# Feed-forward front row by row inside the self attention's output projection, with weights ahead in 16 buffers, 16-bit exponent masks and four rounded pairs of room

## The chip, the cores and the metric

The program runs on one core of one Trainium2 chip. TensorE multiplies, VectorE (DVE in the rows) and ScalarE (ACT) work element by element, GpSimd (POOL) helps, and SyncE (SP) issues the transfers between the chip's main memory and the on-chip tiles. The engines have separate instruction streams and wait for one another by semaphores. The metric is the device time of one execution in microseconds. The granted clock is the share of TensorE's full speed that the chip allowed in a stretch.

## The reference

The block updates x, 4 batches of 128 rows with 1024 columns, three times:

```python
x = x + _L0_xattn_ref(_layernorm(x, axis=-1), ctx_512, ...)
x = x + _L0_attn_ref(_layernorm(x, axis=-1), L0_attn_w_qkv, L0_attn_w_o)
x = x + _L0_ffn_ref(_layernorm(x, axis=-1), L0_ffn_w_fc, L0_ffn_w_proj)
```

The feed-forward part, to which nearly all of the change belongs, works on numbers rounded to an 8-bit float, with one scale for a whole tensor:

```python
def _fp8_matmul(x2d, w):
    scale_x = jnp.maximum(jnp.max(jnp.abs(x2d)) / FP8_MAX, 1e-06)
    scale_w = jnp.maximum(jnp.max(jnp.abs(w)) / FP8_MAX, 1e-06)
    x8 = (x2d / scale_x).astype(jnp.float8_e4m3fn)
    w8 = (w / scale_w).astype(jnp.float8_e4m3fn)
    out = jnp.matmul(x8.astype(x2d.dtype), w8.astype(x2d.dtype).T)
    return out * (scale_x * scale_w)
h = _fp8_matmul(x2d, w_fc)
h = jnp.square(jax.nn.relu(h))
out = _fp8_matmul(h, w_proj)
```

So the first product needs the largest absolute value of all normalised rows before anything can be rounded, and the second needs the largest hidden value, hence the whole first product.

## The kernel before

The token rows lie in four groups b = 0 to 3 of 128 ("row b" from here on), tokens on the partitions and 1024 columns behind each other. One Block (`middle`) holds the cross attention's output projection, the self attention and the self attention's output projection; the next Block (`mlp`) holds the feed-forward part. All engines meet at a barrier between two Blocks. Within a Block every engine's order is the order of the code; where a stage ends on one engine, the next stage's instructions follow.

`output_projection` sums 16 heads for all four rows in 8 banks, two for a row, with three matmuls for each product of split numbers. The last four heads are ordered by rows (`last_tiles`, L1198), so that row 0 is complete first, then rows 1, 2 and 3; `rows_summed` counts them. `row_added` (L1165) on VectorE adds a row's two banks to x in the tile q_lat. `layer_norm` (tag n3) then takes statistics row by row and normalises rows in pairs: aggregates, the square root on ScalarE (L156), one Newton step, and a pass of 1024 columns for each row on VectorE (L147), into xn, which lies in the tile heads.

In `mlp` TensorE turns all 32 squares of xn (L1729), ScalarE copies them into xt (L1788), VectorE finds the largest absolute value per partition in one pass over 4096 columns (L1841), TensorE spreads it to all partitions (`spread_max`, L1724), and VectorE works out the scale. Rounding takes five passes for a tile: ScalarE writes the number in steps of a grid (`ml_lift`, L1791) and scaled (`ml_scaled`, L1792); VectorE masks the lifted number down to its exponent (L1831), then adds (L1835) and subtracts (L1837) it. x8 is the result for the first product, h8 (`ml_h` in the rows) for the second.

The first product has 32 weight tiles of 128 x 1024 in 16-bit floats; the weights were rounded earlier in the program and stored in memory (ffn8). They come through 8 buffers: a tile's successor is asked for when its product is finished (L1698, one queue on SP). The first eight tiles are multiplied slice by slice as x8 appears (L1739), the other 24 one by one (L1748), each into one of 8 banks. VectorE empties a bank by the largest value and the scaled relu (L1854, L1855), ScalarE squares it into h (L1805). The second product has 32 tiles too: tile t of h8 (128 x 512) against a weight tile, 8 matmuls into all 8 banks (L1756). Hidden tiles are rounded in pairs of 1024 columns, the first pair as two singles, into two buffers; `proj_done` frees a buffer. The last four tiles go row by row, after all rounding (`h8_ready` = 32), and VectorE adds each finished row to x (L1888), which SP stores.

## Time and profile before

| | |
|---|---|
| median of 3 runs | 1697.29 us (1692.32 to 1698.78) |
| profiled execution | 1699.46 us |
| its span, first to last instruction | 1697.7 us |
| TensorE busy | 1595.9 us (94%) |
| VectorE busy | 1125.0 us (66%) |
| ScalarE busy | 829.1 us (49%) |
| GpSimd busy | 312.9 us (18%) |
| mean granted clock of TensorE | 0.977 |
| end of the last row's sum in the self attention | 1545.0 us |
| first product of the feed-forward part | 1561.69 to 1621.2 us |
| second product | 1627.77 to 1693.8 us |

A share of busy time is a mean over stages that differ: the last two lines and the one above them make the tail in which the stages follow one another. The page's slices show TensorE at 9 tenths or more nearly everywhere and lower near the end. A matmul's time in the rows contains its way through the array, so back-to-back matmuls start closer together than their own duration.

### The profile page before, as it was taken

The page shows a single profiled execution, that of the slowest core. Times are in us where ns is not written, and L with a number is a line of the kernel's source. Part 1 is how long each engine was busy: PE and PEld are TensorE (multiplying, and loading weights), DVE is VectorE, ACT ScalarE, POOL GpSimd, SP SyncE. Part 2 cuts the span into 40 slices and gives each one's busy share as a digit, 9 for nine tenths or more (in the row PEclk, how much of TensorE's full clock was granted, in tenths as well). Part 3 has the DMA queues.
Part 4 walks back from the last instruction along what each step waited for, and adds up shares of the span by engine and source line. Part 5 has one row for each costly group of instructions (what it writes and reads, how often), then busy time and mean ns, then how long its engine had stood idle before and what let it go on. Part 6 is the DMA issues. An engine that isn't in the chain of part 4 may idle for free. (4 is left out here: it accounts for less than half of the span.)

```text
span 1697.7 us, 26809 instructions
## 1 busy us (share of the span) xinstructions
PE 1595.9 (94%) x9548; PEld 1302.1 (77%) x9548; DVE 1125.0 (66%) x1880; ACT 829.1 (49%) x1394; POOL 312.9 (18%) x164
## 2 busy tenths in 40 slices
PE   7988999989999989999899998998999999997988
PEld 6976888868888777888688887887788788785433
DVE  4126776776776678777777776557766566647887
ACT  2124545453545456666657565335555555333353
POOL 0600500002400007000000001543333344340000
PEclk9998999999999999999999999999999999998999
DMA  8611423323323223122122222434454454321543
GB/s 330 215 38 49 156 82 95 100 71 128 102 76 105 72 78 124 66 75 75 49 64 81 65 85 87 156 105 136 158 199 162 149 188 145 100 86 50 160 116 121
DMA packets 65554, 191.00 MB, mean 113 GB/s; under 512 B 7232, under 2 KB 11456, under 8 KB 64704
## 3 DMA queue, kind: packets, MB, share of 16 engines
q1 hardware_dynamic: 65472, 189.89, 34.2%
q8 instruction: 54, 0.88, 0.2%
q14 instruction: 28, 0.23, 0.0%
HBM read 170.98 MB, written 18.87 MB: 112 GB/s over the span
## 5 line engine op out<-in xcount | busy, mean ns | idle before, releaser
L66 PE MATMUL bank<-xa_kn,xa_pt_hi 128*128 128x256 f32 x1024 | 301.9, 295 | 0.0
L68 PE MATMUL bank<-xa_kn,xa_pt_lo 128*128 128x256 f32 x1024 | 290.3, 284 | 0.0
L67 PE MATMUL bank<-xa_kn,xa_pt_hi 128*128 128x256 f32 x1024 | 290.2, 283 | 0.0
L934 DVE TENSOR_TENSOR xa_pt_lo<-bank,xa_pt_hi 128x512 fp32r<-128x512 f32 x256 | 173.7, 689 | 109.8 <-ACT xa_pt_hi L790 105.6
L790 ACT CAST xa_pt_hi<-bank 128x512 fp32r<-128x512 f32 x256 | 147.5, 592 | 143.9 <-PE bank L627 142.5
L66 PEld LDWEIGHTS bank<-xa_kn,xa_pt_hi 128*128 128x128 f32 x1024 | 195.8, 191 | 14.9 <-issue 11.2
L67 PEld LDWEIGHTS bank<-xa_kn,xa_pt_hi 128*128 128x128 f32 x1024 | 196.3, 192 | 4.0
L68 PEld LDWEIGHTS bank<-xa_kn,xa_pt_lo 128*128 128x128 f32 x1024 | 195.7, 191 | 0.0
L786 ACT CAST xa_kr_hi<-bank 128x512 fp32r<-128x512 f32 x128 | 75.1, 587 | 218.1 <-PE bank L68 218.1
L1136 POOL TENSOR_TENSOR op_w_lo<-op_w,op_w_hi 128x1024 fp32r<-128x1024 f32 x32 | 78.2, 2449 | 490.0 <-ACT op_w_hi L1111 490.0
L917 DVE TENSOR_SCALAR_CACHE_REDUCE xa_probs<-bank 128x512 f32<-128x512 f32 x256 | 165.4, 684 | 2.4 <-PE bank L655 2.4
L66 PE MATMUL bank<-xt_hi,sa_w_hi 128*128 128x512 f32 (+1 forms) x408 | 164.5, 403 | 0.9 <-DVE xt_lo L199 0.6
L627 PE MATMUL bank<-ident,xa_probs 128*128 128x128 f32 x1024 | 152.1, 278 | 7.5 <-DVE xa_pt_lo L934 3.7
L68 PE MATMUL bank<-xt_hi,sa_w_lo 128*128 128x512 f32 (+1 forms) x408 | 156.0, 382 | 0.0
L67 PE MATMUL bank<-xt_lo,sa_w_hi 128*128 128x512 f32 (+1 forms) x408 | 156.0, 382 | 0.0
L1347 POOL TENSOR_TENSOR sa_w_lo<-sa_w,sa_w_hi 128x1024 fp32r<-128x1024 f32 x48 | 118.5, 2472 | 161.2 <-ACT sa_w_hi L1431 161.2
L795 ACT ACTIVATE xa_probs<-xa_probs,xa_neg_max 128x2048 f32<-128x2048 f32 x64 | 128.4, 2007 | 31.5 <-DVE xa_neg_max L924 31.5
L910 DVE TENSOR_TENSOR xa_kr_lo<-bank,xa_kr_hi 128x512 fp32r<-128x512 f32 x128 | 88.5, 691 | 76.5 <-ACT xa_kr_hi L786 76.5
L66 PE MATMUL bank<-kt_hi,xa_wkr_hi 128*128 128x512 f32 x256 | 116.7, 456 | 20.3 <-DVE xa_wkr_lo L901 6.8
L627 PEld LDWEIGHTS bank<-ident,xa_probs 128*128 128x128 f32 x1024 | 120.9, 144 | 10.4 <-DVE xa_pt_lo L934 5.2
L243 POOL TENSOR_TENSOR rope_tmp<-rope_kv,rope_sin 128x512 f32<-128x512 f32 x16 | 19.9, 1242 | 559.9 <-DMA rope_kv<-in_ctx 559.0
L1152 DVE TENSOR_TENSOR op_s<-heads,op_s 128x512 fp32r<-128x512 f32 x32 | 73.2, 2298 | 70.0 <-ACT op_s L1115 70.0
(158 smaller groups left out, 3250.3 us busy)
## 6 DMA issues: line engine op xcount, KB each, us to landing
xa_w_tile<-in_ffn SPq DMA_DIRECT2D x96, 512.0 KB, 3.6
sa_w<-in_wqkv SPq DMA_DIRECT2D x48, 512.0 KB, 5.2
sa_f_raw<-in_ffn SPq DMA_DIRECT2D x32, 512.0 KB, 4.3
ml_w<-ffn SPq DMA_DIRECT2D x64, 256.0 KB, 2.7
qp_wlat<-in_wlat SPq DMA_DIRECT2D x16, 576.0 KB, 6.0
qp_wq<-in_wq SPq DMA_DIRECT2D x16, 512.0 KB, 4.7
rope_kv<-in_ctx SPq DMA_DIRECT2D x4, 2048.0 KB, 10.4
xa_wkv<-in_wkv SPq DMA_DIRECT2D x32, 256.0 KB, 2.6
```

Source lines behind the costliest of these rows:

```text
L66: pe.matmul(out, w_hi, m_hi, start=first, stop=False)
L67: pe.matmul(out, w_hi, m_lo, start=False, stop=False)
L68: return pe.matmul(out, w_lo, m_hi, start=False, stop=last)
L627: mm = pe.transpose(t_bank[c % 2][:, t * P:(t + 1) * P], probs[i][:, col:col + P], mem.ident[:, :])
L786: act.copy(kr_hi[c % 2][:, :], k_bank[:, :]).then_inc(kr_hi_ready, 1)
L790: act.copy(pt_hi[:, c * QT:(c + 1) * QT, :], t_bank[c % 2][:, :].rearrange("p (t s) -> p t s", s=S)).then_inc(pt_hi_ready, 1)
L795: act.activation(probs[i][:, :], probs[i][:, :], ACT.Exp, bias=neg_max[i][:, 0:1], scale=1.0, accum_out=total[i][:, 0:1]).then_inc(exp_don ...
L910: dve.tensor_tensor(kr_lo[c % 2][:, :], k_bank[:, :], kr_hi[c % 2][:, :].bitcast(F32), ALU.subtract).then_inc(kr_lo_ready, 1)
L917: ins = dve.tensor_scalar(probs[i][:, c * W:(c + 1) * W], s_bank[i][:, :], 1.0, None, ALU.mult, ALU.max, accum_out=cmax[i][:, c:c + 1])
L934: dve.tensor_tensor(pt_lo[:, rows, :], t_bank[c % 2][:, :].rearrange("p (t s) -> p t s", s=S), pt_hi[:, rows, :].bitcast(F32), ALU.subtrac ...
L1136: pool.tensor_tensor(w_lo[u][:, :], w[u % 2][:, :], w_hi[u][:, :].bitcast(F32), ALU.subtract)\
L1347: pool.tensor_tensor(w_lo[i][:, :], w[i][:, :], w_hi[i][:, :].bitcast(F32), ALU.subtract)\
```

## The change

- *Front row by row.* A new stage, `hidden_front`, replaces n3 and the turn at the start of `mlp`. It stands in `middle`. VectorE handles rows 0 and 1 together, then row 2, then row 3, and ScalarE writes the normalised rows 0, 1 and 2 (x times rstd plus a shift); row 3 is written by VectorE in halves. The largest value is taken in two parts. TensorE turns row 0 between rows 2 and 3 of the last heads, row 1 in the middle of row 3, and rows 2 and 3 behind it. In the last row the two column halves are summed one after the other (`last_halves`), and each is added when it is there. ScalarE's eight copies into xt follow the last square root.
- *Weights ahead.* 16 buffers for weight tiles; the first eight are loaded from SP behind the self attention's output weights, the other eight when `mlp` starts. TensorE's two products are written out without loops.
- *16-bit masks.* `ml_lift` is a 16-bit float tile, and the mask works on 16-bit words.
- *Four rounded pairs of room.* h8 has four buffers instead of two. The first rounded single is cut into 128 and 384 columns, with a semaphore of its own.
- *Smaller ones.* The row maximum of the hidden values is taken ahead of the last activation, and the very last row's halves of the second product are finished one after the other. The cross attention's projection, which shares the code, gets the halves of its last row too.

```diff
+EXPONENT_BITS_16, HALF_BIT_16 = 0x7F80, 0x0040
...
-    def tensor(pe, turn):
+    def last_halves(pe, t, heads):
...
+        for n in range(2):
+            cols = slice(n * W, (n + 1) * W)
+            for u in heads:
+                mm = product(pe, mem.bank[2 * t + n][:, :], s[u][:, 0, tok], s[u][:, 1, tok],
+                             w_hi[u][:, cols], w_lo[u][:, cols], False, u == NS - 1)
+            mm.then_inc(rows_summed, 1)
...
+    def tensor(pe, turns):
...
         last_tiles(pe, 2, range(NS))
...
+        turns[0](pe)
         last_tiles(pe, 3, (0, 1))
...
+        turns[1](pe)
+        last_halves(pe, 3, (2, 3))
...
+def hidden_front(mem, own, x, xn, ffn8_dram):
...
+    groups = ((0, 1), (2,), (3,))
+    last = B - 1
+
+    def sync(sp, projected):
+
+        sp.wait_ge(projected, 3 * H)
+        for u in range(8):
+            sp.dma_start(w8[u][:, :].bitcast(F32), ffn8_dram[u, :, :]).then_inc(w_in[u], 16)
...
+        row(0)
+        row(1)
+        normalise(0)
+        row(2)
+        normalise(1)
+        dve.wait_ge(ready, 2)
+        sizes(0, 2)
+        last_row()
+        normalise(2)
+        for n in range(2):
+            cols = slice(n * W, (n + 1) * W)
+            dve.tensor_scalar(xn[:, last, cols], x[:, last, cols], moments[:, last, 0:1], rstd[:, last:last + 1],
+                              ALU.subtract, ALU.mult).then_inc(last_ready, 1)
+        dve.wait_ge(last_ready, 2)
+        link(sizes(2, 4))
+        dve.tensor_reduce(largest[:, :], row_max[:, :], AX_X, ALU.max).then_inc(maxed, 1)
...
+        root(0)
+        row(0)
+        row(1)
+        root(1)
+        row(2)
+        root(2)
+        for b in range(B):
+            copies(b)
...
-                self_out.tensor(pe, None)
+                self_out.tensor(pe, [front.turn(0), front.turn(1)])
+                front.turn(2)(pe)
+                front.turn(3)(pe)
...
-                for u in range(NS):
-                    load(u, u)
-                with sp.Fori(1, NG + 1) as j:
-                    for u in range(NS):
-                        sp.wait_ge(fc_summed, NS * j + u - NS + 1)
-                        load(NS * j + u, u)
...
+                for u in range(8, NW8):
+                    load(u, u)
+                with sp.Fori(1, 3) as j:
+                    for u in range(NW8):
+                        sp.wait_ge(fc_summed, NW8 * j + u - NW8 + 1)
+                        load(NW8 * j + u, u)
...
+                for t in range(1, FT - 4):
+                    pe.wait_ge(w_in[t % NW8], 16 * (3 + t // NW8))
+                    pe.wait_ge(h8_ready, 2 * (t // 2) + 2)
+                    proj(t, range(B), range(2), False, False).then_inc(proj_done, 1)
...
                 pe.wait_ge(h8_ready, FT)
...
+                for b in range(B - 1):
+                    for t in range(FT - 4, FT):
+                        mm = proj(t, (b,), range(2), False, t == FT - 1)
+                    mm.then_inc(row_done, 1)
+                for n in range(2):
+                    for t in range(FT - 4, FT):
+                        mm = proj(t, (B - 1,), (n,), False, t == FT - 1)
                     mm.then_inc(row_done, 1)
...
-                    bits = lifted.bitcast(U32)
+                    bits = lifted.bitcast(U16)
...
-                    for v in range(2):
-                        dve.wait_ge(proj_done, 4 * j + 2 * v - 2)
-                        hidden(2 * j + v + DT + 1, lift[v][:, :, :], scaled[v][:, :, :], h8[v][:, :, :], 2)
...
+                    for v in range(NH):
+                        dve.wait_ge(proj_done, 2 * NH * j + 2 * v - 2 * NH + 2)
+                        round_(lift[v % 2][:, :, :], scaled[v % 2][:, :, :], h8[v][:, :, :], NH * j + v + DT + 2,
+                               h8_ready, 2)
```

The order of instructions shows three places. First TensorE before, at the end of the self attention's output projection (`op_w`, `op_s`) and the start of `mlp`; `ident,heads` are the turns of xn:

```order
L68 MATMUL bank<-op_w_hi,op_s 128x512
L1592 UNCONDITIONAL_BRANCH
L1717 UNCONDITIONAL_BRANCH [waits barrier_Pool_Activation_PE_DVE_SP_release]
L1729 MATMUL bank<-ident,heads 128x128 x32
L1724 MATMUL bank<-ident,ml_row_max 128x128 [waits ml_xt,ml_scales0]
```

and now:

```order
L69 MATMUL bank<-op_w_hi,op_s 128x512
L1723 MATMUL bank<-ident,heads 128x128 [waits n3_ready]
L1723 MATMUL bank<-ident,heads 128x128 x7
L1723 MATMUL bank<-ident,heads 128x128 [waits n3_last_ready]
L1723 MATMUL bank<-ident,heads 128x128 x3
L1723 MATMUL bank<-ident,heads 128x128 [waits n3_last_ready]
L1723 MATMUL bank<-ident,heads 128x128 x3
L1753 UNCONDITIONAL_BRANCH
L1882 UNCONDITIONAL_BRANCH [waits barrier_Pool_Activation_PE_DVE_SP_release]
L1887 MATMUL bank<-ident,n_largest 128x128 [waits n3_maxed,n3_xt]
```

The 32 turns behind the barrier are now in front of it, in groups that wait for a row each; 16 more of them stand further up, inside row 3's matmuls. The first instruction behind the barrier is the spread of the largest value.

Next VectorE before, from the end of the last pair's normalisation (`n_rstd`, `heads` is xn) to the scale:

```order
L145 TENSOR_TENSOR n_rstd<-n_rstd,n_newton 128x2 [waits n3_step1]
L147 TENSOR_SCALAR heads<-q_lat,n_moments,n_rstd 128x1024 [waits n3_step1]
L147 TENSOR_SCALAR heads<-q_lat,n_moments,n_rstd 128x1024
L1592 UNCONDITIONAL_BRANCH
L1819 UNCONDITIONAL_BRANCH [waits barrier_Pool_Activation_PE_DVE_SP_release]
L1841 TENSOR_REDUCE ml_row_max<-heads 128x1
L1844 TENSOR_REDUCE ml_all_max<-bank 128x1 [waits ml_spread,ml_scales0]
```

and now:

```order
L1655 TENSOR_TENSOR n_rstd<-n_rstd,n_newton 128x1 [waits n3_step]
L1678 TENSOR_SCALAR heads<-q_lat,n_moments,n_rstd 128x512 [waits n3_step]
L1678 TENSOR_SCALAR heads<-q_lat,n_moments,n_rstd 128x512
L1663 TENSOR_REDUCE n_row_max<-heads 128x1 [waits n3_ready,n3_last_ready]
L1682 TENSOR_REDUCE n_largest<-n_row_max 128x1 [waits n3_step]
L1753 UNCONDITIONAL_BRANCH
L1974 UNCONDITIONAL_BRANCH [waits barrier_Pool_Activation_PE_DVE_SP_release]
L1997 TENSOR_REDUCE ml_all_max<-bank 128x1 [waits ml_spread]
```

The pass over all four rows behind the barrier is gone; a pass over two rows and a joining one stand in front of it, and only row 3 is normalised there, in halves.

Last VectorE before, at the start of the second product's rounding (mask, add, subtract for each piece; `ml_h` is h8):

```order
L1831 TENSOR_SCALAR ml_lift<-ml_lift 128x512
L1835 SCALAR_TENSOR_TENSOR ml_scaled<-ml_lift,ml_scaled 128x512
L1837 SCALAR_TENSOR_TENSOR ml_h<-ml_lift,ml_scaled 128x512
L1831 TENSOR_SCALAR ml_lift<-ml_lift 128x512
L1835 SCALAR_TENSOR_TENSOR ml_scaled<-ml_lift,ml_scaled 128x512
L1837 SCALAR_TENSOR_TENSOR ml_h<-ml_lift,ml_scaled 128x512
L1831 TENSOR_SCALAR ml_lift<-ml_lift 128x1024
L1835 SCALAR_TENSOR_TENSOR ml_scaled<-ml_lift,ml_scaled 128x1024
L1837 SCALAR_TENSOR_TENSOR ml_h<-ml_lift,ml_scaled 128x1024
```

and now:

```order
L1986 TENSOR_SCALAR ml_lift<-ml_lift 128x128
L1990 SCALAR_TENSOR_TENSOR ml_scaled<-ml_lift,ml_scaled 128x128
L1992 SCALAR_TENSOR_TENSOR ml_h<-ml_lift,ml_scaled 128x128
L1986 TENSOR_SCALAR ml_lift<-ml_lift 128x384
L1990 SCALAR_TENSOR_TENSOR ml_scaled<-ml_lift,ml_scaled 128x384
L1992 SCALAR_TENSOR_TENSOR ml_h<-ml_lift,ml_scaled 128x384
L1986 TENSOR_SCALAR ml_lift<-ml_lift 128x512
L1990 SCALAR_TENSOR_TENSOR ml_scaled<-ml_lift,ml_scaled 128x512
L1992 SCALAR_TENSOR_TENSOR ml_h<-ml_lift,ml_scaled 128x512
L1986 TENSOR_SCALAR ml_lift<-ml_lift 128x1024
L1990 SCALAR_TENSOR_TENSOR ml_scaled<-ml_lift,ml_scaled 128x1024
L1992 SCALAR_TENSOR_TENSOR ml_h<-ml_lift,ml_scaled 128x1024
```

The first piece of 512 columns has become one of 128 and one of 384. Behind these rows before goes on to a loop that waits for `proj_done` at once; now two more pairs come before the first such wait.

## Rows read from the trace of the kernel before

In the windows view the columns are the stretch, its length, busy time and instructions of PE, PEld, DVE, ACT and POOL, the granted clock, the DMA share and GB/s. In a timeline they are start, duration, engine, line, operation, output and inputs, sizes, count, and in brackets the idle time before and what ended it.

**Rows 1.** Windows view, four stretches of the tail.

```profile
1530.00:1545.00 15.00, 15.00 (x67) 12.09 (x65) 10.44 (x22) 0.20 (x1) 0.00 (x0) 1.00 0.00 0
...
1564.00:1566.00 2.00, 2.00 (x6) 0.67 (x5) 1.93 (x4) 2.00 (x4) 0.00 (x0) 0.50 0.00 0
...
1566.00:1568.00 2.00, 2.00 (x9) 0.80 (x8) 1.91 (x4) 2.00 (x5) 0.00 (x0) 0.81 0.00 0
...
1627.70:1629.50 1.80, 1.73 (x5) 0.65 (x6) 1.73 (x4) 1.71 (x2) 0.00 (x0) 0.50 0.00 0
```

**Rows 2.** Timeline of TensorE, turns at full clock and in the feed-forward front.

```profile
1145.40 1.04 PE L185 MATMUL bank<-ident,heads 128*128 128x128 f32 x8
...
1551.38 6.19 PE L1729 MATMUL bank<-ident,heads 128*128 128x128 f32 x32 [6.36 <-PEq L1592]
...
1557.41 0.27 PE L1724 MATMUL bank<-ident,ml_row_max 128*128 128x128 f32 x1
```

**Rows 3.** Timeline of TensorE, the two products.

```profile
1561.69 16.46 PE L1739 MATMUL bank<-ml_x,ml_w 128*128 128x512 bf16 x64 [4.01 <-DVE ml_x L1837]
...
1579.63 41.61 PE L1748 MATMUL bank<-ml_x,ml_w 128*128 128x512 bf16 x192 [1.47 <-DMA ml_w<-ffn]
...
1627.77 8.95 PE L1756 MATMUL bank<-ml_w,ml_h 128*128 128x512 bf16 x32 [4.45 <-DVE ml_h L1837]
...
1683.88 9.90 PE L1756 MATMUL bank<-ml_w,ml_h 128*128 128x512 bf16 x32 [3.65 <-DVE ml_h L1837]
```

**Rows 4.** Timeline of VectorE, the feed-forward front.

```profile
1534.15 1.29 DVE L1170 TENSOR_TENSOR q_lat<-bank,q_lat 128x512 f32<-128x512 f32 x2
...
1540.06 1.28 DVE L1170 TENSOR_TENSOR q_lat<-bank,q_lat 128x512 f32<-128x512 f32 x2
...
1545.06 1.29 DVE L1170 TENSOR_TENSOR q_lat<-bank,q_lat 128x512 f32<-128x512 f32 x2 [2.40 <-PE bank L68]
...
1547.70 0.28 DVE L135 BATCH_NORM_AGGREGATE n_moments<-n_stats 128x2 f32<-128x12 f32 x2
...
1549.52 1.54 DVE L147 TENSOR_SCALAR heads<-q_lat,n_moments,n_rstd 128x1024 f32<-128x1024 f32 x2
...
1551.39 4.42 DVE L1841 TENSOR_REDUCE ml_row_max<-heads 128x1 f32<-128x4096 f32 x1 [0.33 <-PEq L1592]
...
1557.79 0.29 DVE L1844 TENSOR_REDUCE ml_all_max<-bank 128x1 f32<-128x128 f32 x1 [1.98 <-PE bank L1724]
```

**Rows 5.** Timeline of ScalarE in the feed-forward part.

```profile
1556.73 1.56 ACT L1788 COPY ml_xt<-bank 128x512 f32<-128x512 f32 x3 [0.23 <-PE bank L1729]
...
1624.77 0.72 ACT L1791 ACTIVATE ml_lift<-ml_h,ml_inv_grid 128x512 f32<-128x512 f32 x1 [1.29 <-DVE ml_inv_grid L1244]
...
1629.54 1.15 ACT L1791 ACTIVATE ml_lift<-ml_h,ml_inv_grid 128x1024 f32 x1
```

**Rows 6.** Chain of waits, the transfer in it (start, duration, what).

```profile
1576.82 2.67 DMA ml_w<-ffn
```

**Rows 7.** Timeline of VectorE in the two products.

```profile
1577.36 0.74 DVE L1855 TENSOR_SCALAR ml_relu<-bank,ml_joint 128x512 f32<-128x512 f32 x1
...
1621.98 0.74 DVE L1855 TENSOR_SCALAR ml_relu<-bank,ml_joint 128x512 f32<-128x512 f32 x1
...
1623.43 0.29 DVE L1868 TENSOR_REDUCE ml_all_max<-bank 128x1 f32<-128x128 f32 x1 [0.48 <-PE bank L1724]
...
1625.52 0.43 DVE L1831 TENSOR_SCALAR ml_lift<-ml_lift 128x512 uint32<-128x512 uint32 x1 [0.59 <-ACT ml_lift L1791]
...
1644.17 0.69 DVE L1831 TENSOR_SCALAR ml_lift<-ml_lift 128x1024 uint32<-128x1024 uint32 x1
...
1644.98 1.23 DVE L1835 SCALAR_TENSOR_TENSOR ml_scaled<-ml_lift,ml_scaled 128x1024 f32<-128x1024 f32 x1
...
1646.31 1.23 DVE L1837 SCALAR_TENSOR_TENSOR ml_h<-ml_lift,ml_scaled 128x1024 bf16<-128x1024 f32 x1
...
1693.82 1.41 DVE L1888 SCALAR_TENSOR_TENSOR heads<-bank,ml_joint,q_lat 128x512 f32<-128x512 f32 x2 [0.32 <-PE bank L1756]
```

More of the change, by code:

```diff
@@ L21 @@
 BF16 = mybir.dt.bfloat16
-U32 = mybir.dt.uint32
+U16, U32 = mybir.dt.uint16, mybir.dt.uint32
 ALU = mybir.AluOpType
@@ L1598, in _ @@
                 self_out.sync(sp)
+                front.sync(sp, attention.summed)
                 attention.sync_last(sp)
@@ L1610, in _, with turned_half, half @@
                     cross_out.tensor_first(pe, u, range(B), True)
-                cross_out.tensor(pe, turn)
+                def turned_half(k):
+                    def half(pe):
+                        for c in range(k * DT // 2, (k + 1) * DT // 2):
+                            turn.slice_(pe, 0, c)
+                    return half
+                cross_out.tensor(pe, [turned_half(0), turned_half(1)])
                 attention.tensor(pe)
-                self_out.tensor(pe, None)
+                self_out.tensor(pe, [front.turn(0), front.turn(1)])
+                front.turn(2)(pe)
+                front.turn(3)(pe)
             @block.scalar
@@ L1626, in _ @@
                 self_out.scalar(act)
-                n3.scalar_warm(act)
-                for g in range(PAIRS):
-                    n3.scalar(act, g)
+                front.scalar(act)
             @block.vector
@@ L1742, in _ @@
                             mm.then_inc(fc_summed, 1)
-                with pe.Fori(1, NG) as j:
-                    for u in range(NS):
-                        pe.wait_ge(w_in[u], 16 * j + 16)
-                        pe.wait_ge(relu_ready, NS * j + u - NS + 1)
-                        for c in range(DT):
-                            mm = pe.matmul(mem.bank[u][:, :], w8[u][:, c * P:(c + 1) * P], x8[:, c, :],
-                                           start=(c == 0), stop=(c == DT - 1))
-                        mm.then_inc(fc_summed, 1)
@@ L1751, in _ @@
-                spread_max(1)
-                def proj(u, rows, first, last):
+                for t in range(NS, FT):
+                    u = t % NW8
+                    pe.wait_ge(w_in[u], 16 * (t // NW8) + 16)
+                    pe.wait_ge(relu_ready, t - NS + 1)
+                    for c in range(DT):
+                        mm = pe.matmul(mem.bank[t % NS][:, :], w8[u][:, c * P:(c + 1) * P], x8[:, c, :],
+                                       start=(c == 0), stop=(c == DT - 1))
+                    mm.then_inc(fc_summed, 1)
@@ L1754, in proj @@
+                pe.wait_ge(relu_ready, FT - NS + 1)
+                spread_max(1, row_max, scales[1])
+                def proj(t, rows, halves, first, last):
                     for b in rows:
-                        for n in range(2):
-                            mm = pe.matmul(mem.bank[2 * b + n][:, :], h8[u // 2 % 2][:, u % 2, b * S:(b + 1) * S],
-                                           w8[u][:, n * W:(n + 1) * W], start=first, stop=last)
-                    return mm
-                def group(j, first, n):
-                    for u in range(n):
-                        pe.wait_ge(w_in[u], 16 * NG + 16 * j + 16)
-                        if first and u == 0:
-                            pe.wait_ge(relu_ready, FT)
-                            pe.wait_ge(h8_ready, 1)
-                        else:
-                            pe.wait_ge(h8_ready, NS * j + 2 * (u // 2) + 2)
-                        proj(u, range(B), first and u == 0, False).then_inc(proj_done, 1)
@@ L1771, in _ @@
-                group(0, True, NS)
-                with pe.Fori(1, NG - 1) as j:
-                    group(j, False, NS)
-                group(NG - 1, False, NS - 4)
-                for u in range(NS - 4, NS):
-                    pe.wait_ge(w_in[u], 16 * 2 * NG)
-                pe.wait_ge(h8_ready, FT)
-                for b in range(B):
-                    for u in range(NS - 4, NS):
-                        mm = proj(u, (b,), False, u == NS - 1)
+                        for n in halves:
+                            mm = pe.matmul(mem.bank[2 * b + n][:, :], h8[t // 2 % NH][:, t % 2, b * S:(b + 1) * S],
+                                           w8[t % NW8][:, n * W:(n + 1) * W], start=first, stop=last)
@@ L1785, in _ @@
             def _(act):
-                for c in range(DT):
-                    act.wait_ge(turned, c + 1)
-                    act.copy(xt[:, c, :], mem.bank[c][:, :]).then_inc(xt_ready, 1)
                 def twice(i, lifted, out, source):
```

233 lines of the change are left out of this document (165 added, 68 removed).

## The prediction

> **What bounds the kernel now.** I read the windows view first, then TensorE's timeline over the tail, then VectorE's and ScalarE's timelines beside it, last the chain of waits. All edits that can move time lie after 1530 us, in the last tenth of the span. In the last 15 us of the self attention's output projection TensorE is busy throughout, at full clock [rows 1], so nothing is to be had before 1545. The tail is another matter. In it TensorE stands still four times: 6.36 us before 32 transposes, 4.01 us before the first feed-forward product, 1.47 us on a weight transfer, 4.45 us before the second product; and once more for 3.65 us before the last 32 matmuls [rows 2, 3]. After each long pause the granted clock stands at 0.50, the lower of its two levels (1.2 of 2.4 GHz), and the next instructions cost double [rows 1]. The reader should see that the tail is a chain of hand-overs: row 3's sum, its normalisation, the turn, the largest value, rounding, product; then again largest value, rounding, product.
>
> **Part 1, the front, row by row.** Before, VectorE adds row 3 from 1545.06, normalises rows 2 and 3 until 1551.06, reduces 4096 columns in 4.42 us; TensorE needs 6.19 us for the 32 transposes at the low clock, so its spread of the maximum starts at 1557.41 and VectorE reads it at 1557.79 [rows 2, 4]. After, I follow VectorE from row 2's arrival, which the diff does not move: 1539.75, since rows 2 and 3 have 24 matmuls each and so row 2 comes midway between the sums of rows 1 and 3 (1534.15 and 1545.06 [rows 4]), with 0.15 of drain.
> - row 2, two adds and two statistics: 2.64 (1545.06 to 1547.70 in the same work on row 3 [rows 4]).
> - moments to scale factor: 1.82 (1547.70 to 1549.52), and a small shift, 0.1 more.
> - largest value of rows 0 and 1: half of 4.42, 2.2.
> - row 3 in halves: 2.7; its moments to scale factor: 1.65 (one row less, no shift).
> - its normalisation in two halves: half of one of the two 1024-column passes each, 0.8 in all 1.54 for both [rows 4]; largest value of rows 2 and 3: 2.2; the last joining reduce: 0.25.
> Sum 14.4, end at 1554.15. The barrier between the blocks takes 0.3 (1551.06 to 1551.38), the spread 0.3, so the value is read near 1554.9 instead of 1557.79: **2.9 us gained**.
>
> What stands beside this. TensorE waits for row 0's normalised values in front of row 3's 24 matmuls, and VectorE waits for these. Row 0's shift is ready near 1538.8 (1534.15 + 2.64 + 1.82 and the shift) and ScalarE's 1024-column pass takes 1.15 [rows 5], so TensorE, free at 1539.6, waits half a microsecond. Two turns of 8 transposes at full clock take 0.8 to 1.0 each [rows 2]. Row 3's first half thus arrives near 1546, its second near 1547.5, against 1545.06; VectorE is busy with rows 0 and 1 until 1546.55, so the delay is covered. If it were not, it would cost its 2.3. ScalarE's eight copies stand behind the last square root (about 1550) and take 0.52 each, 1.56 for 3 [rows 5], ending near 1554.2, beside VectorE's end. The bounds of the whole term are 0 (copies and turns late by as much as is won) and 4.
>
> **Part 2, weights ahead.** The first eight tiles are loaded while the DMA engines move nothing, share 0.00 [rows 1], behind the last output weights in SP's queue, and the next eight at the block's start. The 1.47 us wait on a transfer, 2.67 on the chain of waits, goes [rows 3, 6]. Next late is the first activation, which frees the bank: VectorE has it done at 1577.36 + 0.74 = 1578.10, and TensorE's 64th matmul ends at 1561.69 + 16.46 = 1578.15 [rows 3, 7]. **1.4 us gained**, between 0 and 1.5. The 192 matmuls behind it are paced by TensorE (41.61, or 0.217 each) and stay. The first 64 stay at 16.46 too: TensorE limits them, 64 x 0.217 = 13.9 plus 2.6 lost at the low clock, and the pause in front of them is as long as before.
>
> **Part 3, the second product.** 256 matmuls at 0.217 are 55.5 us; before they last from 1627.77 to 1693.8, 66.0 [rows 3]. Lost are 2.0 in the first 32 at the low clock (8.95 against 6.94), 3.65 of idle and 2.8 of low clock before and in the last 32 (they need all of the rounded tiles; 9.90 against 6.94 and 0.17 of drain), and about 2 in small stalls, since with two pairs of room VectorE may round a pair only when TensorE has finished the one two before. VectorE needs per pair 0.69 + 1.23 + 1.23 and 0.26 of gaps, 3.41 [rows 7]; TensorE needs 16 x 0.217 = 3.47. With four pairs of room the faster one can run ahead, and the last pair is ready before it is asked for, if VectorE is ahead by a whole pair at the end.
>
> The mask decides that. No row shows a 16-bit pass on VectorE. One of 1024 words of 32 bits takes 0.69, one of 512 takes 0.43 [rows 7]; 1024 halves are the bytes of the latter. Ends: 0.69 and 0.43; I take 0.43, the row with the same bytes. Then VectorE's pair is 3.15, it gains 0.32 a pair, over 14 pairs 4.5, more than TensorE's 3.47. At 0.69 it gains 0.06 and TensorE waits some 2.6 at the end, with up to 2.8 of low clock behind it. The Trainium skill, "VectorE: DVE Perf Modes", section "The perf-mode tier table", says that `tensor_scalar` on 16-bit data in SBUF runs at up to 4 elements a cycle against 2 for 32-bit; by it the mask takes an estimated 0.43, and the rival on the mask below would fall away.
>
> After: 55.5 of work, 2.0 of low clock at the start, 0.75 between the first 128-column piece and the rest, 0.2 of drain: 58.4, so 7.6 less. The start also comes earlier. The row maximum no longer stands behind the last activation (0.74, start 1621.98): VectorE reads the spread when that activation ends, 0.3 before the 1623.43 of now [rows 7]. The first piece has 128 columns instead of 512. Now the way from ScalarE's first pass to the first matmul takes 1627.77 - 1624.77 = 3.0 [rows 3, 5]; the passes of 128 columns, worked out from the rows at 512 and 1024, are 0.4 on ScalarE (0.3 of it fixed; 0.72 and 1.15 [rows 5]), a second one 0.3 behind it, and 0.3 each for VectorE's two passes behind that (0.17 fixed; 0.43 and 0.69), with hand-overs 1.55, so 1.4 less. **9.3 us gained** together, between 4 and 11. The splitting adds three VectorE passes, 0.5 us, and VectorE's lead pays them. The Trainium skill speaks against such pieces ("VectorE: DVE Perf Modes", section "The TRN2 errata": every instruction out of SBUF pays a fixed latency, so tiles of 512 or more). The rows agree on the fixed part, and by the rule the sum changes only if VectorE sets the pace.
>
> **Part 4, the end.** The last row's halves are finished apart, so one of the two last passes (1.41 for both [rows 7]) lies beside TensorE's four matmuls: **0.7 us gained**, between 0 and 0.9. The same halves in the cross attention's projection give nothing: TensorE is busy there until it turns the second pair of rows.
>
> **Sum.** 2.9 + 1.4 + 9.3 + 0.7 = 14.3. On the profiled execution's 1699.46 (span 1697.7, 1.8 around it) that is 1685.2; this execution was 2.2 above the median of the runs, 1697.29, from which I get **1683.0**.
>
> **Rivals.**
> - *The front wins nothing.* Row 3 comes 1 to 2.5 later, and where ScalarE's copies are slower than the row above, they end after VectorE. For it: three engines end within 0.3 of one another in my schedule. Against: VectorE has no idle time in it. 1683 + 2.9 = 1686.
> - *The mask gains nothing,* so the wait before the last tiles stays: 2.6 to 5.4 more, 1686 to 1688.
> - *TensorE stays at the low clock longer.* Before, it rises while TensorE works without a break, from 0.50 to 0.81 between 1564 and 1568 [rows 1]. After, the second product begins with two matmuls, a pause, six. If the low level lasts 16 matmuls longer, that is 16 x 0.217 = 3.5: 1686.5. The Trainium skill, "TensorE: Matmul & The Clock Gate", Part 1, names the throttled state as the default that only activity lifts; the 0.50 rows agree.
> - *Code.* The loops of TensorE's two products become straight code, 448 matmuls. If it came late three or four times by the 2.7 of a transfer [rows 6], 8 to 11 would go: up to 1693, no change to be told. Against: the 64 straight matmuls at 1561.69 show no gap beyond the clock.
> - *Slower: VectorE pays for mixed widths.* The two passes behind the mask now read a 16-bit and a 32-bit tile. If such a pass runs at half rate, it takes 0.15 + 2 x 1.08 = 2.3 instead of 1.23, a pair 0.43 + 4.6 + 0.2 = 5.2, and the 15 pairs after the first are paced by it: 15 x 1.75 = 26 more; eight rounded slices of the first product at 2.9 instead of TensorE's 1.73 add about 8. 1683 + 34 = 1717. VectorE becomes the bound from 1.39 a pass; the whole gain is gone from 1.87. Against: the third pass writes 16 bits from 32-bit tiles in the same 1.23 as the one that writes 32 [rows 7].
>
> **How the numbers follow.** Forecast 0.74, front nothing 0.06, mask nothing 0.06, low clock 0.05, code 0.05, mixed widths 0.04. A measurement of this kernel cannot tell less than 0.5%, 8.5 us, from no change: faster means under 1688.8. The forecast and its three near rivals lie there, less some of their upper tails: faster 0.87; same 0.09, mostly code and a short gain; slower 0.04. The forecast's own ends: if the low clock cost nothing at the starts of both products 4.6 less, and some 2 either way from the run (the three of before span 6.5); above it the near rivals, and two of them together. 1677 to 1690.
>
> **What would show it.** TensorE's timeline: 16 transposes inside row 3's matmuls; no idle time before the 65th matmul of the first product; the second product in one stretch of 57 to 59 us, with no pause before its last 32. VectorE's: mask passes of 0.43 at 1024 columns, the others still 1.23. The spread some 3 us earlier after row 2's sum. Wrong would be: a pause that stays before the last tiles, passes over 1.39, gaps in straight code, or an unchanged time from row 2's sum to the spread.

## The result, and the profile after

The changed kernel takes 1684.47 us (median of 6 runs, 1683.64 to 1685.46), the kernel before in the same comparison 1698.41 (6 runs, 1692.32 to 1700.35): 0.9921 of the time, 95% interval 0.9907 to 0.9936, some 14 us less. The profiled execution took 1685.28 us, its span is 1683.5. A second comparison gave 1683.45 (6 runs) and 0.992 (0.9904 to 0.9936).

TensorE's timeline of the tail, to be laid beside [rows 2, 3]:

```profile
1540.21 1.09 PE L1723 MATMUL bank<-ident,heads 128*128 128x128 f32 x8 [0.41 <-ACT heads L1694]
...
1551.50 1.11 PE L1723 MATMUL bank<-ident,heads 128*128 128x128 f32 x8 [2.93 <-DVE heads L1678]
...
1559.28 16.17 PE L1898 MATMUL bank<-ml_x,w 128*128 128x512 bf16 x64 [3.94 <-DVE ml_x L1992]
1575.54 13.97 PE L1907 MATMUL bank<-ml_x,ml_w 128*128 128x512 bf16 x64
...
1618.23 0.29 PE L1887 MATMUL bank<-ident,ml_row_max 128*128 128x128 f32 x1 [1.10 <-DVE ml_row_max L2027]
1621.68 0.95 PE L1916 MATMUL bank<-w,ml_h 128*128 128x512 bf16 x2 [3.15 <-DVE ml_h L1992]
1623.14 4.20 PE L1916 MATMUL bank<-w,ml_h 128*128 128x512 bf16 x14 [0.51 <-DVE ml_h L1992]
1627.93 10.52 PE L1916 MATMUL bank<-w,ml_h 128*128 128x512 bf16 x48 [0.60 <-DVE ml_h L1992]
...
1665.92 13.98 PE L1916 MATMUL bank<-ml_w,ml_h 128*128 128x512 bf16 x64
```

The 32 turns in a row at the low clock are gone (6.19 us, [rows 2]); four groups of 8 stand inside and behind row 3's sum. The wait on a weight transfer ahead of the 65th matmul is gone. The second product has two short waits at its start and none ahead of its last 32 matmuls, where 3.65 us stood [rows 3]. The pauses ahead of both products remain.

VectorE's timeline of the front, for [rows 4]:

```profile
1531.66 1.29 DVE L1170 TENSOR_TENSOR q_lat<-bank,q_lat 128x512 f32<-128x512 f32 x2 [4.04 <-PE bank L69]
...
1539.84 1.29 DVE L1170 TENSOR_TENSOR q_lat<-bank,q_lat 128x512 f32<-128x512 f32 x2 [0.96 <-PE bank L69]
...
1546.36 0.69 DVE L1170 TENSOR_TENSOR q_lat<-bank,q_lat 128x512 f32<-128x512 f32 x1
...
1551.94 2.29 DVE L1663 TENSOR_REDUCE n_row_max<-heads 128x1 f32<-128x2048 f32 x1
1554.26 0.15 DVE L1682 TENSOR_REDUCE n_largest<-n_row_max 128x1 f32<-128x2 f32 x1
1555.37 0.29 DVE L1997 TENSOR_REDUCE ml_all_max<-bank 128x1 f32<-128x128 f32 x1 [0.96 <-PE bank L1887]
```

From row 2's additions (1539.84) on no row up to 1554.26 waits for TensorE. In the second product and at the end VectorE shows, for [rows 7]:

```profile
1620.56 0.20 DVE L1986 TENSOR_SCALAR ml_lift<-ml_lift 128x128 uint16<-128x128 uint16 x1 [0.27 <-ACT ml_lift L1946]
...
1627.70 0.42 DVE L1986 TENSOR_SCALAR ml_lift<-ml_lift 128x1024 uint16<-128x1024 uint16 x1
1628.16 1.23 DVE L1990 SCALAR_TENSOR_TENSOR ml_scaled<-ml_lift,ml_scaled 128x1024 f32<-128x1024 bf16 x1
...
1678.20 2.73 DVE L2050 SCALAR_TENSOR_TENSOR heads<-bank,ml_joint,q_lat 128x512 f32<-128x512 f32 x4 [0.32 <-PE bank L1916]
```

The 16-bit mask of 1024 columns takes 0.42 instead of 0.69; the pass that now reads a 16-bit and a 32-bit tile still takes 1.23. At the end four passes stand back to back, row 2's two ahead of row 3's two.

To compare executions I count from the start of row 0's addition (1531.42 before, 1531.66 after). The tail falls into terms that leave no gap: **front**, from there to the reduce that reads the spread maximum (`all_max`); **first 64**, from there to the end of the 64th matmul of the first product; **weights**, the wait ahead of the 65th; **to spread**, from the 65th matmul to the spread of the row maximum; **second**, from that to TensorE's end; **end**, from that to the end of the span. For after, front is 1555.37 - 1531.66 = 23.71, and second 1665.92 + 13.98 - 1618.23 = 61.67.

| kernel | front | first 64 | weights | to spread | second | end | sum | median |
|---|---|---|---|---|---|---|---|---|
| before | 26.37 | 20.36 | 1.48 | 43.37 | 70.78 | 3.92 | 166.28 | 1698.41 |
| after | 23.71 | 20.08 | 0 | 42.78 | 61.67 | 3.60 | 151.84 | 1684.47 |
| after, second execution | 23.73 | 19.93 | 0 | 42.79 | 61.66 | 3.60 | 151.71 | 1683.45 |
| two rounded pairs (room back) | 23.71 | 20.01 | 0 | 42.79 | 67.17 | 3.61 | 157.29 | 1689.63 |
| 32-bit mask | 23.70 | 19.99 | 0 | 42.79 | 62.81 | 3.63 | 152.92 | 1683.57 |
| both of these | 23.71 | 20.01 | 0 | 42.78 | 69.60 | 3.57 | 159.67 | 1692.47 |
| weights on demand | 23.70 | 19.95 | 1.08 | 42.70 | 62.03 | 3.64 | 153.10 | 1681.88 |
| turns behind row 3 | 23.61 | 20.12 | 0 | 42.78 | 61.66 | 3.57 | 151.74 | 1682.83 |
| old front | 26.01 | 20.58 | 0 | 42.78 | 62.84 | 3.58 | 155.79 | 1687.08 |
| warm first product | 23.73 | 18.19 | 0 | 42.78 | 61.67 | 3.61 | 149.98 | 1682.04 |
| warm second product | 23.72 | 19.81 | 0 | 42.78 | 61.66 | 3.64 | 151.61 | 1683.44 (one run) |
| warm second, tiles single | 23.71 | 19.88 | 0 | 42.79 | 61.21 | 3.61 | 151.19 | 1684.21 (one run) |
| all three together | 23.74 | 18.09 | 0 | 42.78 | 61.20 | 3.28 | 149.09 | 1682.68 |

What lies ahead of row 0's addition is the same code in all kernels with the change, yet that addition began between 1528.91 and 1532.71 in these executions. Differences of the medians below some 3 us are therefore not read below; the terms, which agree to 0.1 or 0.2 where nothing was touched, are.

### The profile page after: what moved, and what is told of

Same layout as the page of the kernel before. It is cut to its first block and busy times, and to the rows that moved or that the text cites. A ratio compares the mean times of both kernels' runs of the same rounds, so it can differ in the third digit from the quotient of the medians.

```text
span 1683.5 us, 26674 instructions
## 1 busy us (share of the span) xinstructions
PE 1590.3 (94%) x9548; PEld 1300.2 (77%) x9548; DVE 1114.1 (66%) x1891; ACT 832.9 (49%) x1400; POOL 313.5 (19%) x164
## 5 line engine op out<-in xcount | busy, mean ns | idle before, releaser
L244 POOL TENSOR_TENSOR rope_tmp<-rope_kv,rope_sin 128x512 f32<-128x512 f32 x16 | 19.8, 1239 | 560.7 <-DMA rope_kv<-in_ctx 559.8
```

## Experiments

My theory after the result: the gain is the sum of separate terms as predicted, the second product being the largest; but its start is paced by VectorE's rounding, where the prediction had the low clock. The rivals are named with each run.

**What room and mask are worth.** Two rounded pairs of room, the 32-bit mask, and both, each in the changed kernel:

```diff
-    NS, NW8, NH = 8, 16, 4
+    NS, NW8, NH = 8, 16, 2
...
-        h8 = several(NH, "h8", [P, 2, T], BF16)
+        h8 = several(4, "h8", [P, 2, T], BF16)
```

> The changed kernel with two rounded pairs of room instead of four; all else stays. Theory (the room pays only at the last four tiles, since VectorE needs 3.02 us a pair and TensorE 3.47): the pairs in the middle still follow without idle time, but the last pair is rounded only after TensorE has finished the one two before it, so TensorE stands still for about 3.1 us before the last 32 matmuls and then takes 9.9 instead of 7.0 for them at the low clock: 5.5 to 6 us slower than the changed kernel. Rival (the room pays in every pair, as in the kernel before with its small stalls): the stretch between the first and the last 32 matmuls is longer as well, by 1 to 2 us, 7 us or more in all. Second rival (the mask alone brought the gain): under 1 us.

```diff
-        scaled, lift = several(2, "scaled", [P, 2, T]), several(2, "lift", [P, 2, T], BF16)
+        scaled, lift = several(2, "scaled", [P, 2, T]), several(2, "lift", [P, 2, T])
...
-                    bits = lifted.bitcast(U16)
+                    bits = lifted.bitcast(U32)
...
```

(with the 32-bit constants in the mask).

> The changed kernel with the lifted number and its mask in 32 bits again; all else stays. Theory: VectorE needs 3.3 to 3.4 us a pair instead of 3.02, still under TensorE's 3.47, but its lead at the end is less than one pair, so TensorE waits 1 to 2.7 us before the last 32 matmuls, with 0 to 2.8 of low clock behind it, and starts about 0.4 later: 2 to 6 us slower, about 3. Rival (with four pairs of room the mask's width is hidden): within 0.5 us.

> The changed kernel with two pairs of room and the 32-bit mask, so the second product's rounding as before but for the first piece of 128 columns. Theory: the second product takes 65 to 66 us again instead of 58.2, 7 to 8 us slower than the changed kernel, a little more than the one with two pairs alone, since VectorE and TensorE then also wait for each other in every second pair (7.24 us for two pairs instead of 6.9). Rival (the two parts add up, each with its own wait): 9 us or more.

Measured against the changed kernel's second term: room 5.5, mask 1.1, both 7.9 us more. TensorE's timeline with two pairs of room:

```profile
1663.73 7.07 PE L1916 MATMUL bank<-ml_w,ml_h 128*128 128x512 bf16 x32
1674.18 8.41 PE L1916 MATMUL bank<-ml_w,ml_h 128*128 128x512 bf16 x32 [3.39 <-DVE ml_h L1992]
```

and with the 32-bit mask, four pairs of room, TensorE first, then VectorE's mask from two pairs running:

```profile
1665.32 7.07 PE L1916 MATMUL bank<-ml_w,ml_h 128*128 128x512 bf16 x32
1673.10 7.07 PE L1916 MATMUL bank<-ml_w,ml_h 128*128 128x512 bf16 x32 [0.71 <-DVE ml_h L1992]
...
1640.06 0.69 DVE L1986 TENSOR_SCALAR ml_lift<-ml_lift 128x1024 uint32<-128x1024 uint32 x1
...
1643.34 0.69 DVE L1986 TENSOR_SCALAR ml_lift<-ml_lift 128x1024 uint32<-128x1024 uint32 x1
```

Room alone removes a pause of 3.39 us ahead of the last 32 matmuls and the 1.34 of low clock behind it (8.41 against 7.07), 4.7 of its 5.5. The mask matters far less than expected: with room VectorE's pair takes 3.28 (1640.06 to 1643.34) even at 32 bits, not the 3.41 I had read from the kernel before. There a pair also waited for its buffer: TensorE's 32 matmuls from 1636.96 on end at 1644.03, and the mask of the pair whose buffer they free starts 0.14 behind them, at 1644.17 [rows 7]. From pair 1 on VectorE has 14 pairs to round, 45.9 us, before the last four tiles may go; TensorE has 13 pairs to multiply, 45.0. So 0.9 of wait by this count, 0.71 measured, and after so short a wait the clock did not fall (7.07 again). With the 16-bit mask 14 pairs are 42.3 us, well ahead. The two parts together cost 7.9, more than 5.5 + 1.1: without room and with the slow mask the small stalls in between grow as well. From pair 1 to the pause ahead of the last 32 matmuls it takes 47.2 us, against 45.7 with two pairs of room alone and 45.1 with the 32-bit mask alone.

**Weights on demand.** SP waits with the load of tile u (8 to 15) until tile u - 8 is summed:

```diff
                 for u in range(8, NW8):
+                    sp.wait_ge(fc_summed, u - 8 + 1)
                     load(u, u)
```

> The changed kernel, but tiles 8 to 15 of the first product's weights are asked for only when tile 0 to 7 has been multiplied, as before; they still have buffers of their own. Theory: TensorE waits 1.5 to 1.7 us before its 65th matmul, and nothing else moves: 1.6 us slower. Rival (the first activation is as late as the transfer): 0.

```profile
1576.23 13.99 PE L1908 MATMUL bank<-ml_x,ml_w 128*128 128x512 bf16 x64 [1.08 <-DMA ml_w<-ffn]
```

TensorE's timeline has the old wait back at its old place, 1.08 instead of 1.47 [rows 3]. That the wait is the transfer's is shown; its size is not the same from one execution to the next, or has to do with the other loads of the two kernels, which I did not separate.

**The front.** First the turns of rows 0 and 1 behind row 3's sum instead of inside it, then the whole front of before:

```diff
-                self_out.tensor(pe, [front.turn(0), front.turn(1)])
+                self_out.tensor(pe, [lambda pe: None, lambda pe: None])
+                front.turn(0)(pe)
+                front.turn(1)(pe)
```

> All counted from row 0's addition of the changed kernel. The turns of rows 0 and 1 stand behind row 3's sum instead of inside it, so that row 3 is summed about 2.1 us earlier (16 turns taken out of it). If VectorE bounds the front (in the changed kernel it has no idle time from row 2's additions at 1539.84 to the largest value at 1554.41), row 3's additions wait for no sum, the last copies of ScalarE end at the same time or before the largest value spreads, and all_max moves by no more than 0.3 us. If it is row 3's sum that bounds the front (the rival), the additions start up to 2 us earlier and the front is up to 2 us shorter.

TensorE's timeline, then VectorE's largest value:

```profile
1545.80 2.78 PE L1723 MATMUL bank<-ident,heads 128*128 128x128 f32 x24
1552.10 1.97 PE L1723 MATMUL bank<-ident,heads 128*128 128x128 f32 x8 [3.52 <-DVE heads L1678]
...
1555.97 0.29 DVE L1999 TENSOR_REDUCE ml_all_max<-bank 128x1 f32<-128x128 f32 x1 [0.96 <-PE bank L1889]
```

Row 3's sum ends where the first group of turns begins, 13.4 us behind row 0's addition instead of 15.9, and nothing is won (23.61 against 23.71). VectorE is the front's bound; ScalarE's last copy into xt ends 0.7 before the end of VectorE's joining reduce in the changed kernel. The 16 turns inside row 3's sum, which delay it by 2.4 us, are covered.

```diff
...
-                front.vector(dve, self_out)
+                front.n3.vector_warm(dve)
+                for g in range(PAIRS):
+                    front.n3.vector(dve, g, lambda b: self_out.row_added(dve, b))
...
+                dve.tensor_reduce(front.largest[:, :], xn[:, :, :].rearrange("p b d -> p (b d)"), AX_X,
+                                  ALU.max, apply_absolute_value=True).then_inc(front.maxed, 1)
...
```

> The changed kernel with the third layer norm and the turns of the kernel before, behind the row sums; weights ahead, masks, room and the second product are those of the changed kernel. Theory (front and weights are terms of their own): from row 0's addition to all_max 26.4 us instead of 23.7, everything behind it as in the changed kernel, so 2.7 us more in the trace. Rival (front gives nothing, since the first product would have started at the same time for another reason): 0.

The front is 2.30 longer (26.01), not the 2.66 between before and after. The remaining 0.36 is what another part of the change does for the old front: row 3's halves are summed apart in this kernel too, so VectorE adds the first one sooner and has both statistics 0.6 earlier; its largest value then takes 0.25 longer to arrive. In the new front VectorE waits for no sum of row 3, so this 0.36 is not a part of its gain that any run shows. The run also brought 1.2 us more in the second product, which I had not expected; its cause is below.

**The clock.** Matmuls whose result is never read fill TensorE's pause ahead of the first product:

```diff
+                for k in range(8):
+                    pe.matmul(mem.bank[7][:, :], w8[0][:, 0:P], w8[1][:, 0:W], start=True, stop=True)
                 for c in range(DT):
                     pe.wait_ge(x8_ready, c + 1)
```

> Eight matmuls of two weight tiles into bank 7, whose result is never read, fill TensorE's wait between the spread of the largest value and the first piece of x8. Theory: the first 64 matmuls take 16.17 us instead of 13.98 because the granted clock is 0.50 for their first 4 us, and not because of VectorE's rounding; with the clock high they take 13.9 to 14.4, so 1.8 to 2.3 us less, first product's start unchanged. Rival: VectorE's rounding of x8 paces them (1.7 us for each 8 matmuls), then under 0.5 us less; between the two, single waits for ml_x show up.

```profile
1555.79 3.19 PE L1896 MATMUL bank<-w,w 128*128 128x512 bf16 x7 [0.38 <-issue]
1559.27 14.37 PE L1900 MATMUL bank<-ml_x,w 128*128 128x512 bf16 x63 [0.28 <-DVE ml_x L1994]
```

In TensorE's timeline the filling matmuls now bear the low clock (3.19 for 7; one record is missing in each group), and the 64 of the product take about 14.4. The term falls by 1.89 against the changed kernel, and by 1.6 against the lowest run that did not touch it (19.81). So 1.6 to 1.9 us of the first product's 16.2 belong to the clock. Then the same ahead of the second product, with 13 matmuls into bank 1:

> Thirteen matmuls whose result is never read fill TensorE's wait between the spread of the row maximum and the first piece of h8. The prediction's reason (2.0 us of the second product's stretch are the low clock's at its start): the stretch from its first matmul to TensorE's end falls from 58.2 to 56.2. Corrected theory (the rounding of the first three pieces and of pair 1 by VectorE paces the start, and the low clock runs in its shadow): the matmuls are faster, wait longer for ml_h, and pair 1 starts at the same time after the first piece, 6.1 to 6.3 us; the stretch stays within 0.3 of 58.2.

```profile
1616.53 2.97 PE L1916 MATMUL bank<-w,w 128*128 128x512 bf16 x13
1619.85 0.59 PE L1921 MATMUL bank<-w,ml_h 128*128 128x512 bf16 x2 [0.35 <-DVE ml_h L1997]
1621.31 1.47 PE L1921 MATMUL bank<-w,ml_h 128*128 128x512 bf16 x6 [0.86 <-DVE ml_h L1997]
1623.05 1.89 PE L1921 MATMUL bank<-w,ml_h 128*128 128x512 bf16 x8 [0.28 <-DVE ml_h L1997]
1626.10 10.52 PE L1921 MATMUL bank<-w,ml_h 128*128 128x512 bf16 x47 [1.16 <-DVE ml_h L1997]
```

The granted clock stays at 1.00 here, the higher level (2.4 GHz). The first 16 matmuls take 3.95 instead of 5.15, but every piece is waited for, and pair 1 starts 6.25 behind the first matmul, as in the changed kernel (1627.93 - 1621.68). The second term is 61.66 against 61.67. The low clock at that start costs nothing as long as TensorE has finished tiles 0 and 1 when pair 1 is rounded.

The rounding takes two engines, and my theory named only one. ScalarE's timeline in the changed kernel, from its first pass to the last one that pair 1 needs, then two passes of VectorE:

```profile
1620.12 0.40 ACT L1946 ACTIVATE ml_lift<-ml_h,ml_inv_grid 128x128 bf16<-128x128 f32 x1 [0.49 <-DVE ml_inv_grid L1261]
...
1624.00 1.14 ACT L1947 ACTIVATE ml_scaled<-ml_h,ml_inv 128x1024 f32<-128x1024 f32 x1
...
1621.93 0.56 DVE L1990 SCALAR_TENSOR_TENSOR ml_scaled<-ml_lift,ml_scaled 128x384 f32<-128x384 bf16 x1 [0.22 <-ACT ml_scaled L1947]
...
1625.23 1.23 DVE L1990 SCALAR_TENSOR_TENSOR ml_scaled<-ml_lift,ml_scaled 128x1024 f32<-128x1024 bf16 x1 [0.16 <-ACT ml_scaled L1947]
```

ScalarE's eight passes follow one another without idle time from 1620.12 to 1625.14, and VectorE waits for them twice behind the first piece, 0.22 and 0.16. So ScalarE sets the time up to pair 1's add and VectorE's last two passes the rest. With the 32-bit mask VectorE has neither wait, and pair 1 starts 6.52 behind the first matmul instead of 6.25: the two engines' chains are that close.

The condition on tiles 0 and 1 matters. In the run with the old front, the windows view shows where it failed (the clock is the third number from the end):

```profile
1624.00:1626.00 2.00, 0.59 (x2) 0.13 (x2) 1.65 (x5) 2.00 (x4) 0.00 (x0) 0.86 0.00 0
1626.00:1628.00 2.00, 1.72 (x5) 0.63 (x6) 1.93 (x5) 2.00 (x3) 0.00 (x0) 0.50 0.02 4
...
1630.00:1632.00 2.00, 2.00 (x6) 0.76 (x5) 1.97 (x3) 1.29 (x2) 0.00 (x0) 0.50 0.49 131
1632.00:1634.00 2.00, 2.00 (x11) 0.82 (x9) 1.90 (x3) 1.27 (x3) 0.00 (x0) 0.94 0.29 50
```

against the changed kernel:

```profile
1617.20:1621.70 4.50, 0.31 (x2) 0.18 (x3) 3.75 (x14) 2.56 (x6) 0.00 (x0) 1.00 0.32 87
1621.70:1623.10 1.40, 0.93 (x2) 0.08 (x2) 1.14 (x4) 1.40 (x4) 0.00 (x0) 0.53 0.00 0
1623.10:1625.00 1.90, 1.86 (x5) 0.73 (x6) 1.83 (x4) 1.90 (x2) 0.00 (x0) 0.50 0.00 0
1625.00:1627.40 2.40, 2.33 (x11) 0.78 (x8) 2.14 (x3) 2.21 (x3) 0.00 (x0) 0.96 0.24 64
```

With the same pause of 3.16 us the clock fell only behind the first two matmuls (0.59 for both, full clock) and stayed low until about 1632. So the next 14 matmuls, from 1626.28 on at twice 0.217 each, end near 1632.3, while VectorE has pair 1 rounded at 1630.9:

```profile
1629.71 1.23 DVE L2002 SCALAR_TENSOR_TENSOR ml_h<-ml_lift,ml_scaled 128x1024 bf16<-128x1024 bf16 x1
```

That is about the 1.17 by which the second term grew. Two other runs lie between. The windows view with the warm first product (first matmul of the second product at 1619.87), then with weights on demand (1622.38):

```profile
1617.00:1619.00 2.00, 0.00 (x0) 0.00 (x0) 1.46 (x9) 1.32 (x4) 0.00 (x0) 0.77 0.28 101
...
1623.00:1625.00 2.00, 2.00 (x6) 0.76 (x5) 1.74 (x3) 2.00 (x3) 0.00 (x0) 0.52 0.00 0
...
1621.40:1622.30 0.90, 0.00 (x0) 0.00 (x0) 0.70 (x4) 0.90 (x3) 0.00 (x0) 0.50 0.00 0
...
1628.00:1630.00 2.00, 2.00 (x10) 0.94 (x9) 1.97 (x3) 1.39 (x2) 0.00 (x0) 0.95 0.26 98
```

Behind the first matmul the low level ended after about 3.5 us in the changed kernel, 5.1 with the warm first product, 5.8 with weights on demand and 7.4 with the old front; the second term grew by 0, 0, 0.36 and 1.17.

**A better version.** If the rounding sets the start, releasing tiles 2 to 7 one by one should win a little. The filling matmuls of the last run stay in; ScalarE's passes and TensorE's waits are cut alike (not shown):

```diff
...
-                for k in range(1, NH):
-                    round_(lift[k % 2][:, :, :], scaled[k % 2][:, :, :], h8[k][:, :, :], DT + 2 + k, h8_ready, 2)
+                for t in range(2, 2 * NH):
+                    v, c = t // 2, t % 2
+                    round_(lift[v % 2][:, c, :], scaled[v % 2][:, c, :], h8[v][:, c, :], DT + 1 + t, h8_ready, 1)
...
```

> The second product with 13 matmuls ahead of it as in the run with the warm second product, and with tiles 2 to 7 of the hidden layer rounded and released one by one (512 columns) instead of as three pairs; pairs from tile 8 on. If VectorE's rounding sets the start, TensorE may begin tile 2 when it alone is rounded (1.66 us behind tile 1 instead of 3.0), VectorE is some 0.8 us behind its old schedule at tile 8, and the way from the spread of the row maximum to TensorE's end falls from 61.7 to 60.9 to 61.2 us, with waits in tiles 2 to 8. If the start is set by something else (clock, weights), it stays at 61.7; if VectorE's lead at the end was needed in full, a pause before the last tiles takes it back.

> What the runs so far offer, together: matmuls in the waits ahead of both products, tiles 2 to 7 rounded singly, and the last two rows finished in halves. Against the changed kernel: 1.9 us less in the first product (as measured), 0.5 to 0.8 less in the second, 0.25 less at the end, where row 2's two passes no longer stand in front of row 3's: 2.7 us less in the trace, about 1682 us. If the parts hide one another, less than 2.

> The changed kernel once more, unchanged, for a comparison on the same chip: 1683 to 1686 us, and the same terms of the trace to within 0.3 us (row 0's addition to the largest value 23.7, from the spread to TensorE's end 61.7 to 62.9, end 3.6).

The kernel with all three, TensorE's timeline and VectorE's last passes:

```profile
1560.27 14.27 PE L1900 MATMUL bank<-ml_x,w 128*128 128x512 bf16 x64 [0.29 <-DVE ml_x L2004]
...
1623.97 12.25 PE L1923 MATMUL bank<-w,ml_h 128*128 128x512 bf16 x56 [0.27 <-DVE ml_h L2004]
1636.91 13.97 PE L1923 MATMUL bank<-ml_w,ml_h 128*128 128x512 bf16 x64 [0.70 <-DVE ml_h L2004]
...
1675.10 4.20 DVE L2063 SCALAR_TENSOR_TENSOR heads<-bank,ml_joint,q_lat 128x512 f32<-128x512 f32 x6 [0.23 <-PE bank L1923]
```

Single tiles win 0.46, a little under what was expected: the wait is not gone but moved to the first whole pair, tile 8 (0.70). Rows 2 and 3 in halves win 0.32 at the end. Together the tail is 2.75 shorter (149.09 against 151.84), as the terms add up to. In time it is 1682.68 (6 runs) against 1683.45 for the changed kernel on the same chip, and 0.9903 (0.9882 to 0.9923) against 0.992 (0.9904 to 0.9936) of before; these overlap, so the gain stands in the trace only.

## Why the prediction was right, and where it was not

The prediction was 1683.0, the time 1684.47; the sum of the terms was 14.3, measured in the trace 14.44. The total is closer than its parts, whose errors (front 0.24 and end 0.38 too high, weights 0.36 and second product 0.40 too low) cancel by luck. Room, mask, weights and front were each taken back in a run; the earlier row maximum, the first piece and the halves of the very last row are read from rows alone.

- **Front**, predicted 2.9, measured 2.66. The cover was the one named: VectorE without idle time, the turns and ScalarE's copies beside it. The run with late turns shows it. Too small in the sum was the way behind VectorE's joining reduce: from its end (1554.41) to the value read it takes 0.96, where the sum has 0.3 for the barrier and 0.3 for the spread. With the old front and row 3's halves summed apart the difference is 2.30; that the halves help the old front I had not priced.
- **Weights**, predicted 1.4, measured 1.48 of wait, and 0.28 of the first 64 matmuls, which I had kept unchanged; their term varies between 19.8 and 20.6 in runs that did not touch it, so no more is to be read in it.
- **Second product**, predicted 9.3, measured 9.70: 0.59 from the earlier row maximum (predicted 0.3), 1.32 from the first piece of 128 columns (1.4), and a stretch of 58.22 instead of 66.01, 7.79 less (7.6). Here the step that failed is "2.0 of low clock at the start, 0.75 between the first 128-column piece and the rest". Their sum, 2.75, is what the start costs: 16 matmuls at 0.217 are 3.47, and pair 1 starts 6.25 behind the first one, 2.78 lost. But the cause is the rounding of the pieces and of pair 1 on ScalarE and VectorE. Removing the low clock won nothing (61.66 against 61.67); releasing single tiles, with the clock high as well, won 0.46. I had added up TensorE's own losses and not asked when pair 1 is delivered. The size was right by coincidence.
- **The first piece.** For the same reason the 1.32 at the first matmul is not kept. The kernel before, TensorE from pair 1's first matmul on:

```profile
1633.11 3.62 PE L1756 MATMUL bank<-ml_w,ml_h 128*128 128x512 bf16 x16
```

Pair 1 started 10.11 behind the spread before (1633.11 - 1623.00) and starts 9.70 behind it now (1627.93 - 1618.23), 0.41 earlier, where the prediction's 1.4 less 0.75 left 0.65. With two pairs of room and the 32-bit mask it starts 9.98 behind it: there the first piece, with what else differs at that start, is worth 0.13. That run's second term is still 1.18 shorter than before, because its last 32 matmuls took 8.75 behind the same pause of 3.65 us and not 9.90. So 1.15 of the measured gain hangs on how long the clock was low in the profiled execution of the kernel before.
- **The end**, predicted 0.7, measured 0.32, below half. The term assumed that VectorE is free when row 3's first half is done; it still has row 2's two passes to do, since row 2 ends one row's matmuls, 1.73 us, before row 3. With row 2 in halves too the other 0.32 came.
- **Ends of the mask.** The choice of 0.43 was right (0.42). The estimate from the Trainium skill ("VectorE: DVE Perf Modes", section "The perf-mode tier table") was 0.43 too, and the trace agrees with 0.42 at 1024 columns. The price of the rival, 2.6 to 5.4, was too high by far: 1.1 with the slow mask. It rested on a pair of 3.41 that held a wait for its buffer, where four pairs of room make it 3.28.
- **Other rivals.** Mixed widths cost nothing (1.23). Code that comes late was not seen: the 64 matmuls at 1575.54 and the 64 at 1665.92 are unbroken at 13.97 and 13.98. A longer low clock did not come in the changed kernel, but it did in two experiments, at 0.36 and 1.17 instead of 3.5, since most of it lies under the rounding.
- **Small pieces.** The rule of the Trainium skill ("VectorE: DVE Perf Modes", section "The TRN2 errata") was said to change the sum only if VectorE sets the pace. At the second product's start it does together with ScalarE, and the rows show the fixed part: a mask takes 0.20 at 128 columns and 0.42 at 1024, two single tiles need 3.3 us where a pair needs 3.0. Three pairs as singles thus put VectorE about 1 us later at tile 8 (an estimate from these rows), where TensorE waits 0.70. That this kept the single tiles to 0.46 is argued from the rows; no run tested it alone.

## To carry to other kernels

A loss that lies at one engine's start is its own only if the data is there: before costing a low clock, work out when the producers, all engines of the chain, deliver the first, second and third piece, and take the later of the two at each. A first piece that comes earlier wins only what the next piece keeps of it, here 0.41 of 1.32. Room pays where a consumer's order asks for several finished tiles at once, here before the last four; in between, equal paces need little of it. A duration read as "start to start" from a stretch with waits holds those waits: take busy time, or a stretch without idle time.

## What was not expected of the hardware

The granted clock did not follow the pause. In the changed kernel it is 1.00 through the 3.15 us of waiting ahead of the second product, drops with the first matmuls, and is back after about 3.5 us; with the old front, the same pause and the same instructions, it drops about a microsecond later and stays at 0.50 for over 6 us. With weights on demand and with the warm first product it dropped while TensorE still stood still, about 1.0 and 1.8 us ahead of the first matmul, behind a pause of 3.15 again. Ahead of the last 32 matmuls a pause of 0.71 left the clock up (7.07 us), pauses of 3.39 and 3.65 brought it down by different amounts (8.41 with two pairs of room, 8.75 with the 32-bit mask as well, 9.90 in the kernel before [rows 3]). Why equal pauses cost so different an amount is open; no run here was made to tell it.
